# First sequence's load and normalisation placed among the weight loads; spare rows of the second stage cleared differently

### What is the reference?

```
x = x + mamba(layernorm(x))        # project, 4-tap convolution, silu, scan over time, gate, project
x = x + ffn(layernorm(x))          # rows and weight rounded to a 6-bit grid in blocks of 32, then x @ w.T + bias
x = x + attention(layernorm(x))    # 16 heads of 16 channels, causal softmax, project
x = x + ffn(layernorm(x))
```

### What was edited?

In the first block SyncE issues the first sequence's input ahead of everything, then the seven loads that the preparation reads (on a semaphore of their own), then the rest. VectorE computes this sequence's statistics and scales before the preparation, ScalarE normalises it and TensorE turns it, all in the first block; ScalarE instead of SyncE gives every semaphore its starting credit. The same steps leave the second block.

In the second stage GpSimd clears rows 96 to 127 of `q_stack` (before: VectorE), and SyncE waits for that ahead of the first row write. Rows 96 to 127 of `k_stack` get ones in a single write of 32-bit pairs (before: zeros in all, then ones in two). TensorE's wait for these clearings stands behind the first maxima instead of ahead of them.

```diff
@@ first block, SyncE
+                    sp.dma_start(x_ahead[:], x_view[0]).then_inc(sem["x_ahead_loaded"], 16)
+                    for dst, src in first_loads:
+                        sp.dma_start(dst, src, allow_slow_non_contiguous=True).then_inc(first_loaded, 16)
                     sp.wait_ge(prep, 1)
                     for dst, src in loads:
                         sp.dma_start(dst, src, allow_slow_non_contiguous=True).then_inc(weights_loaded, 16)
-                    for name in STEPS:
-                        sp.sem_inc(sem[name], CREDIT)
                     sp.wait_ge(weights_loaded, 16 * len(loads))
@@ first block, ScalarE (new)
+                    for name in STEPS:
+                        act.sem_inc(sem[name], CREDIT)
+
+                    act.wait_ge(sem["small1"], at("small1", 0, SMALL))
+                    for t in range(NT):
+                        nc.scalar.activation(x_ahead[:, t, :], x_ahead[:, t, :], ACT.Identity,
+                                             bias=small1[:, 0, NT + t:NT + t + 1],
+                                             scale=small1[:, 1, NT + t:NT + t + 1]).then_inc(sem["applied0"], 1)
+                    for u in range(NU):
+                        act.wait_ge(sem["turned0"], at("turned0", 0, u + 1))
+                        nc.scalar.activation(xt0[:, :, 2 * u * P:2 * (u + 1) * P],
+                                             ps[:, Z_BANK[u % 2], :].rearrange("p (k t) -> p k t", k=KC),
+                                             ACT.Identity).then_inc(sem["feature_major0"], 1)
@@ first block, VectorE
-                    dve.wait_ge(weights_loaded, 16 * len(loads))
+                    nc.vector.memset(stats1[:], 1.0).then_inc(stats_made, 1)
+                    dve.wait_ge(stats_made, 1)
+                    dve.wait_ge(sem["x_ahead_loaded"], at("x_ahead_loaded", 0, 16))
+                    for t in range(NT):
+                        nc.vector.bn_stats(stats1[:, NT + t, :], x_ahead[:, t, :]).then_inc(sem["stats0"], 1)
+                    dve.wait_ge(sem["stats0"], at("stats0", 0, NT))
+                    small_chain(dve, 0, "small1", stats1, small1)
+
+                    dve.wait_ge(first_loaded, 16 * len(first_loads))
@@ first block, TensorE
                     pe.wait_ge(consts_made, 2)
+                    for u in range(NU):
+                        pe.wait_ge(sem["applied0"], at("applied0", 0, 2 * u + 2))
+                        if u >= 2:
+                            pe.wait_ge(sem["feature_major0"], at("feature_major0", 0, u - 1))
+                        for k in range(KC):
+                            for a in range(2):
+                                last = nc.tensor.transpose(ps[:, Z_BANK[u % 2], (2 * k + a) * P:(2 * k + a + 1) * P],
+                                                           x_ahead[:, 2 * u + a, k * P:(k + 1) * P], ident[:])
+                        last.then_inc(sem["turned0"], 1)
                     pe.wait_ge(prep, PREP_TURN)
@@ second block, SyncE (the same steps of sequence 0 leave the other engines)
-                    load_ahead(0)
                     load_x(0)
                     load_ahead(1)
@@ third block
-            N_PREP_B = 6
+            N_PREP_B = 4
+            ONES = float(np.array([0x3f803f80], np.uint32).view(np.float32)[0])
@@ third block, SyncE
                     load_v(0, 0)
+                    sp.wait_ge(q_cleared, 1)
                     rows(0, 0)
@@ third block, TensorE
-                    pe.wait_ge(prep_b, N_PREP_B)
                     for k in FIRST_ITEMS:
                         max_item(0, k)
                     max_turn(0, 0)
+                    pe.wait_ge(prep_b, N_PREP_B)
                     body(0, 0, tiles=False, ffn=False)
@@ third block, GpSimd
+                    nc.gpsimd.memset(q_stack[STACK:P, :, :], 0.0).then_inc(q_cleared, 1)
@@ third block, VectorE
-                    made(nc.vector.memset(q_stack[STACK:P, :, :], 0.0))
-                    made(nc.vector.memset(k_stack[STACK:P, :, :], 0.0))
-                    dve.wait_ge(prep_b, 2)
-                    made(nc.vector.memset(k_stack[STACK:ROWS, :, :], 1.0))
+                    made(nc.vector.memset(k_stack[STACK:P, :, :].bitcast(F32), ONES))
                     made(nc.vector.memset(m_part[:], 3e38))
```

More of the change, by code:

```diff
@@ L177, in build_program @@
         weights_loaded = ctx.enter_context(nc.semaphore("weights_loaded"))
+        first_loaded = ctx.enter_context(nc.semaphore("first_loaded"))
         consts_made = ctx.enter_context(nc.semaphore("consts_made"))
@@ L306, in build_program @@
             b_rows = rest[0:B3, 0, 0:2 * D].rearrange("p (b d) -> p b d", b=2)
+            first_loads = [
+                (xn[:, 0:KC, :], w_ffn.rearrange("(o p) n -> p o n", p=P)),
+                (b_qk[:], b_attn[0:2 * D].rearrange("(c p) -> p c", p=P)),
+                (w_attn_sb[:], w_attn.rearrange("(k p) n -> p k n", p=P)),
+                (b_v[:], b_attn[2 * D:3 * D].rearrange("(c p) -> p c", p=P)),
+                (w_proj_sb[:], w_proj.rearrange("(k p) n -> p k n", p=P)),
+                (b_rows[:, 0, :], b_ffn.partition_broadcast(B3)),
+                (b_rows[:, 1, :], b_proj.partition_broadcast(B3)),
+            ]
             loads = [
                 (w_in_sb[:], w_in.rearrange("(k p) n -> p k n", p=P)),
+                (conv_sb[:], conv_w.rearrange("(c p) a t -> p c (a t)", p=P)),
                 (w_x_sb[:, :, 0:2 * DS], w_x.rearrange("(c p) n -> p c n", p=P)),
@@ L313, in build_program @@
                 (w_out_sb[:], w_out.rearrange("(c p) n -> p c n", p=P)),
[L314 to L317, removed]
                 (b_dt_sb[:], b_dt.rearrange("(c p) -> p c", p=P)),
                 (d_sb[:], d_param.rearrange("(c p) -> p c", p=P)),
[L320 to L323, removed]
             ]
@@ L355, in _ @@
                     made(nc.gpsimd.memset(xc_pad[:], 0.0))
+                @block.scalar
+                def _(act):
+                    for name in STEPS:
[10 more added lines that the diff above has]
+                                             ACT.Identity).then_inc(sem["feature_major0"], 1)
                 @block.vector
@@ L653, in body @@
                             qk(s - 1, 5, front)
[L655 to L659, removed]
                     body(0, late=False, back=False)
@@ L838, in body @@
                             qk_mid(s - 1, 2)
-                    apply(0, 0, range(NT))
-                    feature_major(0, 0, range(NU))
                     body(0, late=False, back=False)
@@ L1002, in body @@
                             qk_lo(s - 1, 2)
[L1004 to L1007, removed]
                     stats_ahead(1)
@@ L1025, in build_program @@
             prep_b = middle.enter_context(nc.semaphore("prep_b"))
+            q_cleared = middle.enter_context(nc.semaphore("q_cleared"))
             q_stack = msb("q_stack", [P, NH, T], BF16)
```

### What did one profiled run look like?

One profiled execution on the slowest core, in us unless ns is written; L12 is line 12 of the kernel. 1 busy time (PEld: TensorE's weight loads), 2 busy tenths in 40 slices (PEclk: granted clock), 3 DMA queues, 4 the chain that ended last, 5 costly groups with the idle time before them and its releaser, 6 DMA issues.

```text
span 3985.0 us, 72324 instructions
## 1 busy us (share of the span) xinstructions
PE 3610.9 (91%) x21960; PEld 1944.1 (49%) x21960; DVE 3210.9 (81%) x5881; ACT 2413.3 (61%) x4290; POOL 340.7 (9%) x523
## 2 busy tenths in 40 slices
PE   5888888888888888579999999999999999999997
PEld 2455555555555554334454454455455454545544
DVE  4888888888888878588888788888888887888884
ACT  4566666666666665237666566666666665666663
POOL 0000000000000000001111111111111111111110
PEclk9999999999999999779999999999999999999998
DMA  2122222222222211354434344433343343233411
GB/s 76 35 75 75 76 75 74 74 74 74 74 74 74 74 64 72 104 81 76 61 67 79 61 71 71 82 65 66 66 70 71 72 82 71 50 76 70 71 28 43
DMA packets 160076, 278.86 MB, mean 70 GB/s; under 512 B 26912, under 2 KB 77280, under 8 KB 151584
## 3 DMA queue, kind: packets, MB, share of 16 engines
q1 hardware_dynamic: 159776, 275.02, 30.2%
HBM read 172.18 MB, written 101.71 MB: 69 GB/s over the span
## 4 chain that ended last, share of the span: by engine, by line
PE 45%; DVE 8%; issue 3%; ACT 1%; DVEq 0%; DMA 0%; ACTq 0%; SPq 0%
PE ps L1163 12%; PE ps L1124 11%; PE ps L1146 11%; DVE m_part L1417 4%; PE ps L1207 3%; PE ps L1189 3%; PE ps L1128 2%; PE ps L1172 1%; ACT prob L1328 1%; PE ps L198 1%; DVE xn_c L266 1%; DVE xq_c L261 1%; PE ps L1180 0%; PE ps L1198 0%; DVE k_stack L1508 0%
## 5 line engine op out<-in xcount | busy, mean ns | idle before, releaser
L1328 ACT ACTIVATE prob<-ps 128x512 f32<-128x512 f32 (+1 forms) x2432 | 1269.7, 579 | 747.9 <-PE ps L1146 614.1
L1417 DVE TENSOR_REDUCE m_part<-ps 128x1 f32<-128x512 f32 (+3 forms) x2432 | 1449.1, 655 | 288.1 <-PE ps L1124 142.1
L1124 PE MATMUL ps<-k_stack,q_stack 96*128 96x512 bf16 (+3 forms) x3072 | 858.2, 334 | 83.2 <-DVE ps L1511 43.8
L1146 PE MATMUL ps<-q_stack,k_stack 128*128 128x512 bf16 (+3 forms) x3072 | 824.1, 329 | 26.2 <-issue 19.4
L1401 POOL TENSOR_SCALAR_AFFINE_SELECT prob<-prob 128x512 f32<-128x512 f32 x512 | 333.8, 664 | 3577.5 <-ACT prob L1328 3577.5
L482 PE MATMUL ps<-xt,w_in_sb 128*128 128x512 f32 x1024 | 494.1, 629 | 116.3 <-DVE rest L943 85.5
L1163 PE MATMUL ps<-prob,v_sb 128*17 128x512 f32 (+3 forms) x6144 | 586.0, 500 | 0.0
L1124 PEld LDWEIGHTS ps<-k_stack,q_stack 96*128 96x128 bf16 x3072 | 290.2, 98 | 406.5 <-DVE m_part L1417 226.8
L1146 PEld LDWEIGHTS ps<-q_stack,k_stack 128*128 128x128 bf16 x3072 | 269.9, 98 | 277.1 <-ACT prob L1328 85.3
L1128 PE MATMUL ps<-mask_qk,ident_h 128*128 128x128 bf16 x2048 | 396.8, 222 | 0.0
L482 PEld LDWEIGHTS ps<-xt,w_in_sb 128*128 128x128 f32 x1024 | 197.2, 201 | 364.4 <-issue 239.3
(11 more groups left out here) (138 smaller groups left out, 4187.0 us busy)
## 6 DMA issues: line engine op xcount, KB each, us to landing
parts_dram<-part SPq DMA_DIRECT2D x192, 256.0 KB, 2.0
q_stack<-parts_dram SPq DMA_DIRECT2D x384, 128.0 KB, 4.3
k_stack<-parts_dram SPq DMA_DIRECT2D x384, 128.0 KB, 6.5
v_dram<-v_aug SPq DMA_DIRECT2D x16, 1088.0 KB, 4.6
v_sb<-v_dram SPq DMA_DIRECT2D x16, 1088.0 KB, 5.8
x_ahead<-in_L_attn_a_x SPq DMA_DIRECT2D x16, 1024.0 KB, 5.2
x_res<-in_L_attn_a_x SPq DMA_DIRECT2D x16, 1024.0 KB, 7.5
mid_dram<-x_mid SPq DMA_DIRECT2D x16, 1024.0 KB, 5.0
```

The costliest lines, as they stand in the source:

```text
L1124: last = nc.tensor.matmul(out_cols, q_stack[0:STACK, h, qt * P:(qt + 1) * P], k_stack[0:STACK, h, seg * BANK:seg * BANK + w], start=True, ...
L1146: last = nc.tensor.matmul(ps[:, E_BANK[x % 3], m * w:(m + 1) * w], k_stack[:, h, kb * P:(kb + 1) * P], q_stack[:, h, q0:q0 + w], start=Tru ...
L1328: nc.scalar.activation(prob[:, y % PROBS, j * PACK[i]:(j + 1) * PACK[i], 0:w], ps[:, E_BANK[x % 3], 0:PACK[i] * w].rearrange("p (h q) -> p ...
L1417: nc.vector.tensor_reduce(m_part[:, seg, j:j + heads, qt], src, axis=AX.X, op=ALU.max, negate=True).then_inc(sem["max_read"], 1)
```

### How fast was the old version?

| what | value |
|---|---|
| median of 3 runs | 3979.84 us (3979.66 to 3982.51) |
| the profiled execution | 3986.67 us, span 3985.0 us |
| TensorE, VectorE, ScalarE, GpSimd busy | 91%, 81%, 61%, 9% |
| last step of the weights' preparation on VectorE ends | 30.73 us |
| first projection of the first stage starts | 50.04 us |
| first stack load of the second stage is issued | 1677.49 us |
| DMA from 1712 to 1724 us | 132 GB/s, busy share 1.08 |
| first score of the second stage starts | 1746.31 us |

### What was expected?

The prediction took the starts of both stages as bound by serial waits, not an engine's throughput. Net 19.5 us from the first stage plus 15 from the second, 34.5 off 3979.84, gave 3945 us, range 3937 to 3957.

### What happened to the run time?

The edit saved 0.9% of the run time.

| | before | changed |
|---|---|---|
| median | 3981.18 us (3979.66 to 3982.79, 4 runs) | 3944.56 us (3941.63 to 3949.97, 4 runs) |
| span of the profiled execution | 3985.0 us | 3948.2 us |
| first projection of the first stage starts | 50.04 us | 27.39 us |
| first stack load of the second stage issued | 1677.49 us | 1657.18 us |
| first exponential of the second stage starts | 1746.95 us | 1711.67 us |

The ratio is 0.991, 95% interval 0.9892 to 0.9927: the changed kernel is faster by 36.6 us. By the table, the projection starts 22.65 us earlier, the second stage 20.31 us and its first exponential 35.28 us, so 14.97 us come from the opening of the second stage. The span is 36.8 us shorter; the last 1.5 us lie behind the first exponential, where no instruction differs.

The account below looks back on a forecast made before the run.

Parts of the forecast that it names:

- The first stage's chain would hide behind the preparation: First stage's start: load, statistics, normalising and turning end near 21 us, while VectorE's weight preparation of 13.6 us still runs.
- The projection would start near 29 us: First stage: first projection after the preparation, which starts about 13.5 and takes 13.6 plus 1.3 us; 21 us earlier.
- 1.5 us would come back: First stage: second sequence's load follows the residual load, delaying its statistics; 1.5 us given back, net gain 19.5.
- The first maximum would wait only for the stack's loads: Second stage's start: TensorE waits for twelve 128 KB loads, landing near 1692 us, instead of 43.80 us for VectorE's clearing.
- The first score would come near 53.5 us behind the load: Second stage: row writes share the queue with stacks and values; first score near 1731 instead of 1746.31 us, 15 us gained.
- GpSimd's clearing would take at most 14 us and end in time: Second stage: GpSimd's clearing of 32 rows takes 7 to 14 us and ends before the first score.
- The rival in which it takes 90 us: Second stage: GpSimd's clearing takes some 90 us, holds back the first row write, eats both gains: 3989 us; slower 0.02.
- Nothing later would swallow the gain: After both stage starts: steady bodies are unchanged, so the whole 34.5 us comes off 3979.84.

### Why was the prediction right?

The main cause, outright: the kernel became 36.6 us faster because two serial openings were taken off the path that sets the end. With only the first block changed it took 3958.84 us against 3980.83, 22.0 us less; adding the second stage's changes brings 14.3 us more, of which the shorter clearing is the working part. The long bodies between were bound by their own work and simply started earlier: five of them, from the second on, took 494.4 us before and 494.3 us after. The forecast was 3945 us with 34.5 us off; 3944.56 was measured.

**The first stage's chain would hide behind the preparation.** It did. The forecast had it ready near 21 us and it was ready at 19.79, which is what the forecast's own terms add up to (load at 1, 5.4 us to land, 13.4 us of work). With the load early but the normalising left where it was, the kernel took 3956.15 us and the first projection started at 41.02 us instead of 27.39. So about 12 to 14 us come from hiding statistics, scales, normalising and turning, and 9.0 us from the order of the loads: 3.8 us because the preparation, whose weights are asked for first, ended at 26.89 instead of 30.73, and 5.2 us because the input had long landed then.

**The projection would start near 29 us.** It started at 27.39. The forecast charged the preparation 1.3 us for TensorE still turning the input. That step was mis-sized: the preparation took 13.5 us (13.06 to 26.59) against 13.6 before. TensorE's turning did delay its copy of the turned weight by 0.55 us, and it got that back in the small matmuls behind, which took 1.26 us instead of 1.91.

**1.5 us would come back, because the second sequence's load queues behind the residual copy.** The mechanism was right and the size too small: of 22.65 us gained at the projection, 20.31 arrived at the second stage, so 2.3 us came back. VectorE waited 9.27 us for that load and its first convolution started 11.1 us behind the projection instead of 7.2. Asking for that load first moved the last silu of the first body from 32.3 to 29.7 us behind the projection, where it was before the change, and the store of the first sequence's residual from 121.6 to 118.9 us, where 119.2 was measured before. With the input loaded early but normalised in the second block, so that the second load had no residual copy right ahead of it, it was 119.3. So the load's queueing accounts for the loss. That the repair shortens the whole was not shown: in the one execution made the next three bodies took 2.7 us longer than in the changed kernel, as they did in another execution with the load order as changed.

**The first maximum would wait only for the stack's loads, near 14.5 us behind the first.** It came 14.11 us behind, with DMA named as what ended the wait. The change has two parts there, shorter clears and maxima that do not wait for them, and the forecast took both as one. Runs separate them: with the wait put back ahead and the clears short, the first maximum came 13.54 us behind the load and the kernel took 3949.41 us, within the changed kernel's spread. With the clears long and the wait moved, the first exponential came 68.39 us behind the load instead of 54.49, because VectorE both clears and reduces the maxima. The clears alone matter. Whether it is GpSimd's taking of `q_stack` or the single write of ones in `k_stack` was not run; the rows suggest the single write, since VectorE's clear of `q_stack` held it for 8.5 us and the two writes of `k_stack` for 25.7 us, and by an estimate from the changed kernel's rows the queue would have hidden those 8.5 us.

**The first score would come near 53.5 us behind the load (1731 against 1677.5), since the row write queues behind stacks and values.** Measured: 53.8 us to the weight load of that score and 54.5 us to the exponential that follows it; in the kernel before, that exponential came 69.5 us behind. Of the 21.2 us by which the first maximum came sooner, 6.2 went to that queue. The row write landed 7.8 us after issue instead of 1.9; issuing it before the last two groups' stacks restored 1.9 us and brought the exponential to 47.86 us behind the load. The Trainium skill, page "DMA: Bandwidth & Descriptors", section "Queues, rings and completion order", says that the DMAs that one engine issues share one ring on each DMA engine and are consumed in ring order. By that rule a small write is taken up only behind the loads ahead of it on its rings, and these two landing times agree.

**GpSimd's clearing would take at most 14 us and end in time.** It took 13.75 us and ended 31 us ahead of the first row write. The rival in which it takes 90 us has nothing for it: GpSimd's rows in the kernel before (1.91 us for 2176 elements a partition, 3.52 us for 4108) already spoke for about 14 us at 16384.

**Nothing later would swallow the gain.** It held within the spread. From the first exponential to the end of the span it took 2238.1 us before and 2236.5 us after, but 2227.5 with the first block alone, though no instruction there differs. Such a spread is larger than the 2.1 us by which the sum of the terms, 34.5, missed 36.6, so that remainder can't be given to a cause.

### What carries over to other kernels?

Look at the first microseconds of each stage for an engine that waits while the next input needs nothing it waits for; hiding a chain of 13 us there brought 11.6 us of the whole here, with TensorE busy for 91% of it. Where a wait names an instruction, ask what that engine must do next as well: moving the wait alone brought 1.1 us here, and the shorter clears 13.9, since the same engine had to read the results. And whatever is brought forward lands in the queue of someone else: a small write on the critical path should be issued before bulk loads that are not needed yet.

### What did the runs show of the hardware?

A memset's time went by elements, not bytes or partitions, and its row shows only part of the time that it held VectorE. The three clears of the kernel before, one right behind the other:

```profile
1679.26 6.88 DVE L1505 MEMSET q_stack<- 32x8192 uint32 x1 [6.19 <-issue]
1687.80 6.88 DVE L1506 MEMSET k_stack<- 32x8192 uint32 x1 [1.66 <-issue]
...
1698.15 13.71 DVE L1508 MEMSET k_stack<- 2x16384 bf16 x1 [3.47 <-issue]
```

The rows alone give 0.84 ns per element for 32-bit words in 32 partitions and for bf16 in 2 partitions. But they end 8.54 us (1686.14 to 1694.68) and 17.18 us (to 1711.86) apart, 1.04 and 1.05 ns per element. So the idle time of 1.66 and 3.47 us that the profile puts ahead of them goes with the number of elements too, and is counted with them when one asks what a clear costs. The Trainium skill, page "VectorE: DVE Perf Modes", section "Zero memsets can be issued as uint32 (trn2)", says that a memset takes one cycle per element whatever the type; the trace agrees that the type makes no difference, and the changed kernel applies it to a value other than zero, by writing two bf16 ones as one 32-bit pattern. GpSimd's clearing was issued as 16384 bf16 elements and its row has 13.75 us, against 8.54 us of VectorE for the same bytes as 32-bit words; nothing follows it on GpSimd that would show whether the row is all of it.

The stack loads of the same program moved at different rates in different executions: 130 GB/s in windows of 12 us of the changed kernel, 137 and 139 in the one with the wait put back, 155 in the one with the second sequence's input asked for first, where nothing of those loads was altered. Rows of the first and the last of these, with the window, its length, busy time of PE, PEld, DVE, ACT and POOL, TensorE's granted clock, the DMA share and GB/s. The changed kernel:

```profile
1672.00:1684.00 12.00, 11.06 (x51) 4.62 (x49) 11.56 (x21) 0.00 (x0) 0.00 (x0) 0.64 1.08 130
```

and then the other:

```profile
1673.00:1685.00 12.00, 11.04 (x43) 3.63 (x41) 12.00 (x22) 0.00 (x0) 0.00 (x0) 0.64 1.08 155
```

The DMA engines are fully busy in both. Since the row write waits for the queue to drain, the rate decides when the second stage really opens: its first exponential came 54.5 us behind its first load at 130 GB/s, 51.9 us at 137 to 139 and 46.9 us at 155. Why the rate differs was not found.
